# Halves for the shared expert turned by transposing transfers, and the table of units cut into six pieces

### Which function is being tuned?

```python
x = x + attention(layernorm(x), ctx, boxes)
xf = layernorm(x).reshape(T, 128)                    # T = 8192 tokens
scores = sigmoid(xf @ gate_w + bias)
top_scores, top_idx = top_k(scores, 2)
top_scores = top_scores / (sum(top_scores) + 1e-06)
...
combined = 0.1 * sum over the two experts of gate * (gelu(xf @ up_w[e] + up_b[e]) @ down_w[e] + down_b[e])
shared = (gelu(xf @ sw_up + sb_up) @ sw_down + sb_down) * 0.1
out = shared + combined
x = x + out / (max(abs(out)) + 1e-06)
```

### What does the change do?

The two bf16 halves for the shared expert are no longer made from the turned group in PSUM. SyncE issues, for each tile of 128 tokens, one transposing transfer from the row halves in SBUF (high and low side by side, 128 x 256 bf16, 64 KB) into `xnT`: four for each group, 64 in all. ScalarE's copy and VectorE's subtraction are gone, 16 times each, and TensorE's next turn waits for one reader of PSUM less. A row buffer may be filled again only when its transfers have landed. Of VectorE's table, which ran in one piece after shared group 7, six pieces now run after the groups 8 to 13. The waits of SyncE for the table's first step, and the pad stores behind it, stand behind all 64 transfers in its program.

```diff
@@ sync
+            for c in range(C):
+                sp.wait_ge(rh_s, c + 1)
+                sp.wait_ge(rl_s, c + 1)
+                if c >= RX:
+                    sp.wait_ge(up_s, (c - RX + 1) * FB)
+                for q in range(Q):
+                    sp.dma_start_transpose(xnT[:, c % RX, :, q * P:(q + 1) * P], row[:, c % R, q, 0, 0:P].bitcast(BF16)).then_inc(xn_ld[c % RX], 16)
             sp.wait_ge(pad_s, 2)
             sp.wait_ge(tab_s, 1)
@@ vector
-            def turned_low(c):
-                dve.wait_ge(xh_s, c + 1)
-                dve.tensor_tensor(xnT[:, c % RX, 1, :], ps[:, c % 2, :], xnT[:, c % RX, 0, :], ALU.subtract).then_inc(xl_s, 1)
...
-            def table():
...
+            def table_uses():
...
+            def table_sums():
...
             for c in range(C):
                 shared(c)
-                if c == 7:
-                    table()
+                if c == 8:
+                    table_uses()
+                elif c == 9:
+                    table_sums()
+                elif c == 10:
+                    table_experts()
+                elif c == 11:
+                    table_ahead()
+                elif c == 12:
+                    table_starts()
+                elif c == 13:
+                    table_numbers()
             result(C - 1)
@@ scalar
                 if c >= R:
                     act.wait_ge(sent[c % R], 16 * 2 * Q * (c // R))
+                    act.wait_ge(xn_ld[(c - R) % RX], 16 * Q * ((c - R) // RX + 1))
...
                 act.activation(xT[:, c % 2, :], ps[:, c % 2, :], ACT.Copy).then_inc(xe_s, 1)
-                if c >= RX:
-                    act.wait_ge(up_s, (c - RX + 1) * FB)
-                act.activation(xnT[:, c % RX, 0, :], ps[:, c % 2, :], ACT.Copy).then_inc(xh_s, 1)
                 rows_again(c)
@@ tensor, turn
                     pe.wait_ge(xe_s, c - 1)
-                    pe.wait_ge(xl_s, c - 1)
@@ tensor, shared_up
                 if j == 0:
-                    pe.wait_ge(xl_s, c + 1)
+                    pe.wait_ge(xn_ld[c % RX], 16 * Q * (c // RX + 1))
```

More of the change, by code:

```diff
@@ L974, in middle_block @@
     hd_s, rh_s, rl_s = sem("s_gelu_high_copied"), sem("rows_high"), sem("rows_low")
+    xn_ld = [sem(f"parts_turned{v}") for v in range(RX)]
     NR = 4
-    rn_s, rc_s, id_s, xT_s, xe_s, xh_s, xl_s = (sem(n) for n in (
-        "rows_normed", "rows_copied", "rows_numbered", "x_turned2", "x_turned_out2", "x_turned_high", "x_turned_low"))
+    rn_s, rc_s, id_s, xT_s, xe_s = (sem(n) for n in (
+        "rows_normed", "rows_copied", "rows_numbered", "x_turned2", "x_turned_out2"))
     lg_s, z_s, sig_s, mask_s, rank_s, pos_s, dest_s, step_s = (sem(n) for n in (
@@ L1201, in result, with made @@
                                   w["down_bias"][:, E:E + 1, :].to_broadcast([P, Q, P]), ALU.add).then_inc(out_s, 1)
-            def table():
[L1204 to L1210, removed]
+            t = 0
+            def made(ins):
+                nonlocal t
+                ins.then_inc(tab_s, 1)
+                t += 1
+                dve.wait_ge(tab_s, t)
+            def table_uses():
                 own = base[0:1, K, :]
@@ L1221, in table, with table_experts @@
                 made(dve.tensor_tensor_scan(cum[:, :], used[:, :], row_of[:, :], 0.0, ALU.add, ALU.add))
+            def table_experts():
                 made(dve.tensor_tensor(past[:, :, :], num[:, :].unsqueeze(2).to_broadcast([1, N, E]),
@@ L1224, in table, with table_ahead, table_starts @@
                 made(dve.tensor_reduce(exp_f[:, :], past[:, :, :], X, ALU.add))
+            def table_ahead():
                 made(dve.tensor_tensor(past[:, :, :], past[:, :, :], used[:, :].unsqueeze(1).to_broadcast([1, N, E]), ALU.mult))
                 made(dve.tensor_reduce(start_f[:, :], past[:, :, :], X, ALU.add))
+            def table_starts():
                 made(dve.tensor_tensor(start_f[:, :], num[:, :], start_f[:, :], ALU.subtract))
@@ L1230, in table, with table_numbers @@
                 made(dve.scalar_tensor_tensor(start_f[:, :], exp_f[:, :], float(CAP), start_f[:, :], ALU.mult, ALU.add))
+            def table_numbers():
                 made(dve.tensor_copy(exp_i[:, :], exp_f[:, :]))
@@ L1244, in norm_and_route @@
                     rows_low(c)
-                    turned_low(c)
                 choice(k)
@@ L1265, in shared @@
                     rows_low(g)
-                    turned_low(g)
                 hidden_parts(c, 2)
```

### What does the profiler show before the change?

One profiled execution on the slowest core, in us unless ns is written; L12 is line 12 of the kernel. 1 busy time (PEld: TensorE's weight loads), 2 busy tenths in 40 slices (PEclk: granted clock), 3 DMA queues, 4 the chain that ended last, 5 costly groups with the idle time before them and its releaser, 6 DMA issues. The chain is left out here.

```text
span 1224.0 us, 49828 instructions
## 1 busy us (share of the span) xinstructions
PE 1060.2 (87%) x18020; PEld 856.1 (70%) x18039; DVE 990.8 (81%) x1818; ACT 826.3 (68%) x1514; POOL 686.1 (56%) x964
## 2 busy tenths in 40 slices
PE   2379999999999999999999994566678899999868
PEld 2258788788878787888888773444456788899723
DVE  6668889998888889899888877847677588888737
ACT  5567777777777777777777756777746455555456
POOL 3445555555555555555555532777773477777700
PEclk9689999999999999999999997578889899999979
DMA  3321111111111111111111105211140344444257
GB/s 110 163 47 38 27 35 31 35 31 32 30 32 34 31 35 28 35 31 35 30 32 32 29 13 165 71 51 49 51 85 28 69 93 91 95 89 94 61 178 234
DMA packets 144470, 75.92 MB, mean 62 GB/s; under 512 B 73486, under 2 KB 138001, under 8 KB 144020
## 3 DMA queue, kind: packets, MB, share of 16 engines
q1 hardware_dynamic: 135700, 58.18, 19.3%
q0 software_dynamic: 8704, 16.87, 4.5%
HBM read 38.33 MB, written 28.26 MB: 54 GB/s over the span
## 5 line engine op out<-in xcount | busy, mean ns | idle before, releaser
L303 POOL TENSOR_TENSOR logits<-logits,inverse_sums 128x512 f32<-128x512 f32 x128 | 136.3, 1086 | 183.2 <-DVE inverse_sums L536 183.2
L597 ACT ACTIVATE mapped_values<-ring_psum 128x512 f32<-128x512 f32 x256 | 152.9, 597 | 105.6 <-PE ring_psum L705 96.1
L881 POOL DMA_INDIRECT results_dram<-e_y,e_numbers x144 | 156.9, 1090 | 76.4 <-issue 42.3
L897 ACT ACTIVATE e_hidden<-e_up_psum,up_biases 128x256 f32<-128x256 f32 x288 | 113.1, 475 | 98.8 <-PE e_up_psum L926 92.9
L705 PE MATMUL ring_psum<-value_map_parts,ctxT_parts 128*64 128x512 bf16 x1536 | 178.3, 382 | 0.0
L403 DVE TENSOR_TENSOR keys_and_queries<-ring_psum,bias_cols 128x512 f32<-128x512 f32 x256 | 166.7, 684 | 8.5 <-PE ring_psum L691 8.5
L1069 POOL DMA_INDIRECT slots_dram<-m_rows,rows_to_fill x128 | 133.5, 1043 | 51.9 <-issue 37.5
L705 PEld LDWEIGHTS ring_psum<-value_map_parts,ctxT_parts 128*64 128x64 bf16 x1536 | 89.6, 111 | 65.0 <-issue 2.0
L509 DVE TENSOR_REDUCE row_maximum<-scores_and_gates_psum 128x8 f32<-128x512 f32 x128 | 82.4, 686 | 54.6 <-PE scores_and_gates_psum L719 54.6
L759 PE MATMUL out_psum<-mapped_values,probs_turned_sb 128*64 128x128 f32 x2048 | 125.9, 276 | 0.7 <-ACT probs_turned_sb L592 0.7
L759 PEld LDWEIGHTS out_psum<-mapped_values,probs_turned_sb 128*64 128x64 f32 x2048 | 110.5, 137 | 11.7 <-issue 10.8
(11 more groups left out here) (226 smaller groups left out, 2962.2 us busy)
## 6 DMA issues: line engine op xcount, KB each, us to landing
c_results<-results_dram SPq DMA_DIRECT2D x16, 512.0 KB, 4.9
gate_sides_tile<-gate_sides_dram SPq DMA_DIRECT2D x256, 18.8 KB, 1.7
x_tile<-in_x SPq DMA_DIRECT2D x64, 64.0 KB, 1.8
ctxT_tile<-in_ctxT SPq DMA_DIRECT2D x64, 64.0 KB, 2.0
key_centres<-key_table_dram SPq DMA_DIRECT2D x64, 64.0 KB, 4.0
x_again<-in_x SPq DMA_DIRECT2D x64, 64.0 KB, 1.8
out<-c_out SPq DMA_DIRECT2D x16, 256.0 KB, 3.6
gate_sides_dram<-x_sb SPq DMA_DIRECT2D x2, 1600.0 KB, 7.0
```

Source lines behind the costliest of these rows:

```text
L303: pool.tensor_tensor(z[:, u, heads, :], z[:, u, heads, :], inv[:, u, heads].unsqueeze(2).to_broadcast([P, HP, S]), ALU.mult).then_inc(p_s, 1)
L597: act.activation(vp[:, n // 2, n % 2 * K4:(n % 2 + 1) * K4, :], ring[n % 3][:, :, :], ACT.Copy).then_inc(ve_s, 1)
L881: pool.indirect_dma_start(results, bass.IndirectOffsetOnAxis(idn[:, q, k:k + 1], 0), y[:, q, k, :], None, bounds_check=2 * T * P - 1, oob_ ...
L897: ins = act.activation(hid[:, u, j, :], ph[:, u, j, :], ACT.Gelu, bias=w["up_bias"][:, bass.ds(e, 1), j:j + 1].rearrange("p e j -> p (e j)"))
```

### How fast was the old version?

| | |
|---|---|
| device time, median of 3 runs (lowest to highest) | 1227.01 us (1226.24 to 1228.99) |
| profiled execution: its own time / its span | 1225.69 us / 1224.0 us |
| busy, whole span | PE 87%, PEld 70%, DVE 81%, ACT 68%, POOL 56% |
| 780 to 795 us (routing of groups 4 to 7) | PE 5.93, DVE 13.86, ACT 9.29, POOL 11.46 of 15 us; granted clock 0.50 |
| 855 to 870 us (shared groups with others) | PE 11.23, DVE 8.53, ACT 13.52, POOL 11.67; clock 0.89 |
| 900 to 915 us (from the table's last third on) | PE 12.35, DVE 10.35, ACT 7.82, POOL 11.56; clock 0.77 |
| 930 to 945 us (shared groups alone) | PE 14.65, DVE 11.77, ACT 10.51, POOL 1.78; clock 1.00 |
| scatter of rows, 128 issues on POOL | 759.1 us (first) to 931.0 us (last) |

### What did the forecast say?

The prediction took TensorE to bound the middle from 902 us, with VectorE busy before the shared expert. It summed 5.7 (table) and 2.3 (halves) to 8 us, so 1219 us, with 1211 to 1227 us in 8 of 10 cases.

### Did it help?

The edit saved 0.67% of the run time.

The kernel takes 1219.93 us (median of 7 runs, 1216.59 to 1222.51) against 1227.01 us before (median of 7 runs, 1225.43 to 1229.85): ratio 0.9933, 95% interval 0.9916 to 0.9950, so 0.5% to 0.8% faster. The profiled execution of after took 1218.37 us.

What follows compares the result with a forecast made beforehand.

Steps and rivals of the forecast that it cites:

- The table, 5 to 6.5 us expected: Shared expert, VectorE's table: cut into pieces of 0.5 to 1.5 us that mostly fit VectorE's slack, it gives back 5 to 6.5 us.
- the 6.8 us counted: Shared expert at the table: results before and after stand 12.11 us apart, 6.8 more than the steady 5.27.
- the slack: Shared groups: about 1.1 us on VectorE in each; the two largest table pieces exceed it slightly.
- ScalarE's copy buys nothing: Shared groups that take in others: losing the 0.60 us copy buys almost nothing, as ScalarE's 1.54 us wait grows by as much.
- VectorE's eight subtractions ahead of the shared expert, 2 to 3 us expected: Before the shared expert: eight subtractions (5.4 us) go, and with waits for the logits unchanged 2 to 3 us are gained.
- The transfers are early: Transposing transfers of the halves: at most 1.6 us each, 64 in 102 us, against some 160 us available.
- The prediction's way to a slower kernel: Transposing transfers: at 3.2 us each, 64 end at 970 us, group 15 needs them about 940; kernel 1251 us; slower 0.12.
- The scatter stays below the new end: End of the middle: the scatter, ending at about 932 us, stays below the middle's new end of 939.

### Why was the prediction right?

The forecast was 1219 us, faster; measured were 1219.93 us, 7.1 us less than before where 8 were forecast. That it came within 1 us is in part chance: the seven runs of after spread over 6 us, and the sum's terms were 5.7 us for the table and 2.3 for the halves, where the pair of traces shows 4.8 and 1.8. The main cause is the end of a stall of TensorE behind the table that VectorE computes. In one piece the table made the results of shared groups 6 and 7 stand 12.11 us apart instead of the steady 5.27, and TensorE stood idle for 5.46 us in it. Cut up, it lets the stretch from the result of group 6 to that of group 13 take 40.19 us instead of 44.96, 4.8 us less. This part repeats: in five executions with the six pieces at this place the stretch took 39.68 to 40.19 us, and in the two with the table in one piece 44.96 and 45.03. With the table cut up alone the kernel took 1224.75 us against 1228.56 (ratio 0.9967). The rest comes from VectorE's subtractions ahead of the shared expert, and it is more in the times than in the traces: with the transfers in place and the table in one piece the kernel took 1224.79 us against 1228.56 (ratio 0.9974), while of the lead of 3.54 us ahead of the shared expert only 1.78 us are left at group 6 in the trace. By the times alone the two parts can't be ranked, as the intervals of the two ratios overlap.

The stall in the trace of the kernel before: TensorE's first product behind it, and two windows after it (columns: stretch, length, busy time and number of instructions of PE, PEld, DVE, ACT and POOL, granted clock, DMA share, GB/s).

```profile
902.38 0.29 PE L1453 MATMUL s_down_psum<-expert_parts,s_hidden_parts 128*128 128x128 bf16 x1 [5.46 <-DVE s_hidden_parts L1193]
```

```profile
902.00:905.00 3.00, 2.62 (x16) 1.78 (x17) 2.04 (x4) 1.27 (x2) 2.39 (x3) 0.50 0.45 124
905.00:908.00 3.00, 2.78 (x24) 2.16 (x24) 1.72 (x3) 0.98 (x2) 2.39 (x3) 0.58 1.12 145
```

- **The table, 5 to 6.5 us expected, right in mechanism and too high in size.** The measured 4.8 us lie below this range, and two errors partly cancelled. The stall cost more than the 6.8 us counted: the next interval was 1.23 us long too (6.50 us), so 8.1 us in all, for a table that held VectorE 6.2 us. TensorE's wait makes 5.46 us of them. The other 2.6 fall where its granted clock was 0.50 (902 to 905 us) and 0.58 (905 to 908 us), before it was 1.00 again; the prediction had no term for the clock. And the pieces cost 3.3 us, not about one. The step that missed is the slack: the prediction counted 1.1 us of idle time on VectorE in each group, and took a piece under that as free. But the idle time lies in two places, 0.21 us behind the result, where the pieces were put, and 0.81 us ahead of the third subtraction. Behind the result a piece of 0.98 us cost 0.38 us, and two of 1.6 us cost 1.05 and 1.04. So 0.56 to 0.60 us of these pieces was free: the 0.21, and about half of the 0.81, of which 0.40 still stood idle in these groups. A shorter piece of 0.67 us cost 0.39, which this doesn't explain. With the same pieces ahead of the third subtraction the groups lost 0.94 us in all instead of 3.30, and the kernel took 1217.32 us.
- **ScalarE's copy buys nothing, right.** With the copy put back the kernel took 0.9935 of before's time, against 0.9933 without it. The wait for VectorE behind it grew from 1.54 to 2.00 us in one group; over 745 to 945 us that wait rose from 10.6 to 15.2 us. This holds with VectorE's subtraction gone; the next point has what the copy cost beside it.
- **VectorE's eight subtractions ahead of the shared expert, 2 to 3 us expected.** In the trace they bring 3.54 us up to the end of the routing of groups 4 to 7, and with the subtraction put back 2.88 of these are lost again and the kernel takes 1222.08 us. The prediction took all eight, at 0.68 us each, and let the waits take back about half; in fact the gain comes from the four of groups 4 to 7 alone. There the trace of before has VectorE busy almost without a break through the statistics of the late groups. Each subtraction holds it 0.60 us until its next instruction, and two of them wait for ScalarE's half:

```profile
779.83 0.69 DVE L1122 TENSOR_TENSOR m_xT_parts<-m_turn_psum,m_xT_parts 128x512 bf16<-128x512 f32 x1 [0.79 <-ACT m_xT_parts L1333]
...
783.51 0.69 DVE L1122 TENSOR_TENSOR m_xT_parts<-m_turn_psum,m_xT_parts 128x512 bf16<-128x512 f32 x1 [0.26 <-ACT m_xT_parts L1333]
```

That is 4 x 0.60 + 1.05 = 3.45 us. For groups 0 to 3 VectorE has to wait for the logits anyway: in front of the routing of groups 2 and 3 that wait was 0.76 us before and is 2.45 us after, and the routing ends 29.00 and 28.99 us after the middle's first instruction on VectorE. Behind the routing a part of the 3.54 us gets lost, which the prediction didn't foresee: 1.78 us are left at group 6 in the first profile of after. In the five executions without the subtraction group 6's result came 146.94 to 148.99 us after the middle's start, and in the three with it 148.49 to 151.60; the means are 1.6 us apart, but the two ranges overlap. So the 2 to 3 us forecast for the kernel's time lie between what the traces (1.6 to 1.8) and the times (3.2 us by the ratio of 0.9974, 3.8 by the medians) give, and no run shows them more closely.
- **The transfers are early, right.** The expected bound was 1.6 us each, taken from the spacing of the expert stage's loads of twice the size. They take 1.25 us of SyncE's queue each (median; the longest 3.73), land 2.6 us after issue, and the last is issued at 871.4 us, some 60 us ahead of the last group's products; TensorE shows no wait for them. The prediction's way to a slower kernel, 3.2 us for each transfer, did not come. SyncE's issues are the only ones that transpose here; the Trainium skill, "DMA: Bandwidth & Descriptors", section "DMA Transpose (X-bar)", has the plain transposing transfer issued from SyncE or ScalarE alone; all of them stand on the queue SPq in this trace, and no run here issued one from another engine. The DMA share rose from 0.16 to 0.41 from 780 to 795 us, and GpSimd's scatter, whose packets the profile counts on the same 16 DMA engines, kept its pace: 128 issues from 758.8 to 928.1 us, from 759.1 to 931.0 before, with a median of 0.96 us each in both.
- **The scatter stays below the new end, right, by a margin of 10 us.** Its last issue runs from 928.1 to 929.1 us, and the last result starts at 939.2 us.

### What carries over to other kernels?

A block of small instructions on an engine that is not the bottleneck can cost more than its own length: here 6.2 us of them cost 8.1 us, 5.46 as the bottleneck's wait once its buffers were used up and the rest while TensorE's clock was low afterwards. If it is cut up, look in the timeline of the steady state for where in the period the engine idles longest, and put the pieces there: the sum of the idle time says less than its place (0.94 us lost instead of 3.30 with the same pieces).

When two engines take turns, an instruction taken off one of them may only lengthen its wait for the other. Compare the distance between the instructions around it, not the busy share: here 2.61 us became 2.59.

### What did the runs show of the hardware?

**The same instructions took up to 2.9 us longer in one execution than in another, most of it by TensorE's clock.** The kernel that has only the table cut up is the kernel before up to shared group 7, yet its group 6 came 2.88 us later. From the result of group 3 to that of group 4 it took 10.51 us where before took 9.21, and there TensorE's granted clock was 0.50 for the first 3 us (865.64 to 868.64) where it was 1.00 in before (865.36 to 868.36). The interval behind it has another 1.06 us, and about 0.5 us more came ahead of the two. The intervals that differ are those with a stretch of little work for TensorE: the one with the routing of the last groups was 14.43 us in two of the eight profiled executions and 15.48 to 15.50 in the other six, the one ahead of it 9.21 to 9.54 in four and 10.48 to 10.54 in four. The trace of after and that of before, windows around that routing, TensorE's ranking in the last of each (columns as in the two windows above):

```profile
872.00:875.00 3.00, 0.90 (x14) 0.66 (x11) 1.68 (x4) 2.63 (x4) 2.39 (x3) 1.00 0.25 69
875.00:878.00 3.00, 1.77 (x8) 0.83 (x9) 2.73 (x10) 2.02 (x4) 2.39 (x3) 0.50 0.13 44
878.00:881.00 3.00, 2.25 (x13) 1.06 (x10) 2.66 (x11) 0.99 (x2) 2.14 (x3) 0.50 0.13 44
881.00:884.00 3.00, 2.50 (x29) 2.47 (x31) 1.00 (x3) 1.63 (x2) 2.33 (x3) 0.50 0.16 50
```

```profile
875.00:878.00 3.00, 0.81 (x13) 0.63 (x11) 1.68 (x4) 2.50 (x3) 2.39 (x3) 1.00 0.19 65
878.00:881.00 3.00, 1.22 (x8) 0.62 (x9) 2.76 (x9) 2.25 (x5) 2.39 (x3) 0.87 0.13 44
881.00:884.00 3.00, 2.34 (x13) 1.15 (x11) 2.62 (x12) 0.90 (x2) 2.29 (x3) 0.56 0.13 44
884.00:887.00 3.00, 2.38 (x41) 2.10 (x43) 1.96 (x6) 1.94 (x3) 2.19 (x3) 1.00 0.16 50
```

In the first window of each TensorE was busy for 0.90 and 0.81 us of 3, and behind it the clock falls to 0.50 (1.2 GHz; in before it is 0.50 from 881 to 883 us, inside the window that reads 0.56). In after it stays there through the ranking, and VectorE waits 2.00 us for the ranks; in before it is back at 1.00 (2.4 GHz) by then, and VectorE waits 0.94 us. From the mask to the use of the ranks it is 4.89 us against 3.83, the whole 1.06 us of the interval. This is where 1.06 of the 3.54 us that the missing subtractions bring went in the profiled execution of after. The Trainium skill, "TensorE: Matmul & The Clock Gate", section "What's actually happening", says that the gate watches TensorE's activity in a rhythm that doesn't start with the kernel, so that the point of change varies. The eight executions fit that, with two lengths of one interval for the same instructions, but no run controls that rhythm. Whether the kernel's new order makes the longer interval likelier is open: of the three executions with the subtraction one had it, and of the five without it all five.

**A gain of 2 to 3 us ahead of group 6 can't be read from one pair of traces.** In the profiled execution with the transfers in place and the table in one piece the middle was 0.3 us longer than before, while ten timed runs had the kernel faster by 0.13% to 0.39%; that execution was the slowest of the ten. From group 6 on, where TensorE bounds the stage, the same stretch took 39.68 to 40.19 us in five executions.
